# Layer 0's feed-forward stage: dense experts replaced by 39 tiles of routed slots with gathered weights

**Profiler page.** How to read it: one execution, slowest core, us unless ns; L and a number is a source line. 1 busy time by engine, 2 the same in 40 slices (tenths; PEclk the granted TensorE clock), 3 DMA queues, 4 the chain that set the end, 5 groups by cost and what they waited for, 6 DMA issues and landing times.

```text
span 2227.3 us, 35203 instructions
## 1 busy us (share of the span) xinstructions
PE 1897.9 (85%) x12508; PEld 1268.5 (57%) x12508; DVE 1538.0 (69%) x3622; ACT 909.8 (41%) x2081; POOL 559.7 (25%) x681
## 2 busy tenths in 40 slices
PE   6888889999998587888878777777899999987897
PEld 2444435565555466776757555454677677665444
DVE  8888854454434899999984688874556666665557
ACT  2666651111111266566654455423344344433331
POOL 3222200000000233333323545211123233323330
PEclk8999999999999699899998899979999999999879
DMA  4543212000000433333302353207200000000966
GB/s 100 143 121 63 61 26 81 1 0 1 0 1 3 93 76 77 71 77 72 77 28 66 92 159 103 66 1 233 81 16 32 22 14 3 1 1 3 296 201 276
DMA packets 159965, 157.91 MB, mean 71 GB/s; under 512 B 84120, under 2 KB 138656, under 8 KB 155856
## 3 DMA queue, kind: packets, MB, share of 16 engines
q1 hardware_dynamic: 150480, 146.18, 24.0%
q0 software_dynamic: 6144, 8.82, 1.2%
q10 hardware_dynamic: 3168, 0.66, 0.1%
HBM read 103.14 MB, written 60.82 MB: 74 GB/s over the span
## 4 chain that ended last, share of the span: by engine, by line
PE 55%; DVE 31%; issue 7%; ACT 5%; DMA 1%; POOL 1%; ACTq 0%; DVEq 0%; POOLq 0%; SPq 0%
PE psum L984 11%; PE psum L1004 5%; PE psum L3076 5%; PE psum L3002 3%; PE psum L382 3%; DVE sbuf L535 3%; DVE sbuf L1540 3%; PE psum L3069 2%; DVE sbuf L1547 2%; PE psum L3051 2%; PE psum L345 2%; PE psum L3038 1%; PE psum L1903 1%; PE psum L367 1%; DVE sbuf L1569 1%
## 5 line engine op out<-in xcount | busy, mean ns | idle before, releaser
L984 PE MATMUL psum<-sbuf 128*128 128x512 f32 (+1 forms) x544 | 245.7, 594 | 0.0
L182 POOL TENSOR_TENSOR sbuf<-sbuf 128x1 f32<-128x1 f32 x128 | 72.7, 570 | 651.3 <-DVE sbuf L174 651.0
L3381 ACT ACTIVATE sbuf<-psum,sbuf 128x128 f32<-128x128 f32 x256 | 113.8, 454 | 188.3 <-DVE sbuf L3221 188.3
L535 DVE TENSOR_REDUCE sbuf<-psum 128x2 f32<-128x512 f32 x256 | 164.8, 685 | 31.6 <-PE psum L345 30.5
L1678 ACT ACTIVATE sbuf<-psum 128x512 f32<-128x512 f32 x256 | 139.8, 597 | 105.8 <-PE psum L1404 92.3
L1110 DVE SCALAR_TENSOR_TENSOR sbuf<-sbuf,psum 128x512 f32<-128x512 f32 (+1 forms) x68 | 46.8, 688 | 196.9 <-ACT sbuf L1173 196.9
L1173 ACT ACTIVATE sbuf<-psum 128x512 f32<-128x512 f32 (+1 forms) x68 | 40.7, 598 | 309.0 <-PE psum L984 309.0
L984 PEld LDWEIGHTS psum<-sbuf 128*128 128x128 f32 (+1 forms) x544 | 100.0, 187 | 105.6 <-issue 103.1
L682 ACT ACTIVATE sbuf<-psum 128x1024 f32<-128x1024 f32 x128 | 130.7, 1023 | 42.6 <-PE psum L367 35.8
L1004 PE MATMUL psum<-sbuf 128*128 128x256 f32 (+1 forms) x544 | 129.2, 380 | 0.7 <-DVE sbuf L1115 0.7
L345 PE MATMUL psum<-sbuf 112*128 112x256 bf16 x512 | 105.1, 290 | 22.6 <-DVE sbuf L535 17.1
(11 more groups left out here) (396 smaller groups left out, 4425.4 us busy)
## 6 DMA issues: line engine op xcount, KB each, us to landing
l_pair_outputs<-sbuf SPq DMA_DIRECT2D x24, 512.0 KB, 7.3
sbuf<-in_l_gu_pairs SPq DMA_DIRECT2D x32, 384.0 KB, 12.4
sbuf<-l_pair_outputs SPq DMA_DIRECT2D x16, 768.0 KB, 14.7
sbuf<-l_q_parts SPq DMA_DIRECT2D x16, 384.0 KB
l_q_parts<-sbuf SPq DMA_DIRECT2D x64, 96.0 KB, 2.1
sbuf<-l_q_parts SPq DMA_DIRECT2D x32, 192.0 KB
l_k_parts<-sbuf SPq DMA_DIRECT2D x64, 96.0 KB, 2.0
sbuf<-l_k_parts SPq DMA_DIRECT2D x32, 192.0 KB
```

What stands on the lines that cost most here:

```text
L535: dve.tensor_reduce(top3[:, 2 * hp:2 * hp + 2, c], score_bank[v % 2].rearrange("p (j t) -> p j t", j=2), AXX, ALU.max, negate=True).then_i ...
L984: last = pe.matmul(up_bank[v % 2][0:M, n * BANK:(n + 1) * BANK], wn[:, k, fs], xt_t[blk % 2][:, k, :], start=(k == 0), stop=(k == KD - 1))
L3381: last = act.activation(e_t[u % 3][:, j * P:(j + 1) * P], score_bank[:, j * P:(j + 1) * P], ACT.Exp, bias=mt[:, j:j + 1], scale=rq[:, lo + ...
```

**Timings so far.**

| | before |
|---|---|
| device time, median of 3 runs | 2223.92 us (2222.67 to 2229.87) |
| the profiled execution: time, and span of the core | 2228.67 us, 2227.3 us |
| PE busy | 1897.9 us (85%) |
| DVE busy | 1538.0 us (69%) |
| ACT busy | 909.8 us (41%) |
| POOL busy | 559.7 us (25%) |
| costliest group: up products of layer 0's FFN (L984), 544 | 245.7 us |
| down products of layer 0's FFN (L1004), 544 | 129.2 us |
| scatter of layer 3's rows on POOL (L3453), 96 | 95.6 us, 995 ns each |
| chain that ended last, share of PE and of DVE | 55% and 31% |
| bytes read and written in HBM | 103.14 MB and 60.82 MB, 74 GB/s over the span |

**Task.**

```python
router = xf @ gate_w.T
probs = jax.nn.softmax(router.astype(jnp.float32), axis=1)
top_p, top_i = jax.lax.top_k(probs, TOPK)                       # E, TOPK = (8, 2)
combine = jnp.zeros((n, E)).at[jnp.arange(n)[:, None], top_i].set(top_p)
h1 = jnp.einsum('nc,efc->enf', xf, expert_fc1)
h2 = jnp.einsum('nc,efc->enf', xf, expert_fc2)
out_e = jnp.einsum('enf,ecf->enc', jax.nn.silu(h1) * h2, expert_proj)
y = jnp.einsum('ne,enc->nc', combine, out_e)
s1, s2 = xf @ shared_fc1.T, xf @ shared_fc2.T
shared = jax.nn.silu(s1) * s2 @ shared_proj.T
y = y + jax.nn.sigmoid(xf @ shared_gate_w.T) * shared
...
x = x + jnp.tanh(g_xattn[0]) * _L0_xattn_ref(_layernorm(x), ctx_2048, ...)
x = x + jnp.tanh(g_ffn[0]) * _L0_ffn_ref(_layernorm(x), ...)
```

**Change tried.** Layer 0's FFN is divided in two. The shared expert alone stays in the form of before: 704 hidden columns are 6 column tiles a block, 24 in all, and the product with the router's weights and its multiplication are gone; the sigmoid of the shared gate scales the rows when they are added to x (`dve_add_shared`). The norm and routing of blocks 1 to 3 start at column tiles 2, 5 and 8, and each takes five, so that they overlap. Products with a triangle of ones count, for each token and expert, its rank among that expert's tokens (`pe_rank`), and VectorE makes slot numbers from them (`dve_tiles`, `dve_slots`). GpSimd scatters the normed rows, with their weight and pair number, to slots in DRAM (32 scatters of 128 rows). The slots make 39 tiles of 128 rows, each of one expert (4096 pairs fill 32, and seven more cover the remainders of eight experts). For each tile a gather brings the weights of its expert (128 rows of 1216 f32, 622 KB), SP loads the rows of two tiles at a time (264 KB), and the output rows are scattered to DRAM by pair number. When all are stored, each block's pairs are loaded, added and folded into x (`dve_fold`). The slots are cleared by ten DMAs during the attention ahead.

```diff
-HID0 = E0 * F0 + FS0
-NF0 = -(-HID0 // P)
+NF0 = -(-FS0 // P)
+FH0 = F0 // 2
+NTOP0 = NB * P * 2
+NT0 = NTOP0 // P + E0 - 1
+NROW0 = NT0 + 1
+N_CLEAR0 = 10
+DX0 = D + 2
+EW0 = KD * 2 * F0 + 2 * D
+NW0 = 6
+L0_WIDE_AT = 43246
...
+            if 3 <= b < 3 + N_CLEAR0:
+                ffn.sp_clear(b - 3)
...
+    x_slots = m.dram("l0_slot_inputs", [NROW0 * P, DX0], F32)
+    pairs = m.dram("l0_pair_outputs", [NTOP0, D], F32)
...
-    rows = [min(P, HID0 - f * P) for f in range(NF0)]
+    pro_bank, rank_bank = m.bank(0), m.bank(1)
+    rows = [min(P, FS0 - f * P) for f in range(NF0)]
+    ROUTE_AT = {1: 2, 2: 5, 3: 8}
...
+    def routing_at(v):
+        return [(blk, v - at) for blk, at in ROUTE_AT.items() if 0 <= v - at < 5]
...
-    def pe_select(v):
-        blk, f = divmod(v, NF0)
-        if f == 0:
-            pe.wait_ge(*ct_ready.at(blk + 1))
-        if v:
-            pe.wait_ge(*gated.at(v))
-        pe.matmul(sel_bank[0:rows[f]], w.sel[:, f * P:f * P + rows[f]], ct_t[blk % 2], start=True, stop=True).then_inc(*selected.up())
...
+    def pe_rank():
+        n = NB * E0
+        pe.wait_ge(*picked.at(NBLK))
+        pe.wait_ge(*set_ready.at(4))
+        pe.matmul(rank_bank[:, 0:n], before, pick_t, start=True, stop=False, skip_group_check=True)
+        for b in range(NB - 1):
+            pe.matmul(rank_bank[:, (b + 1) * E0:n].rearrange("p (b e) -> p b e", e=E0), ones, pick[:, b:b + 1, :].broadcast_to([P, NB - 1 - b, E0]),
+                      start=False, stop=False, skip_group_check=True)
+        pe.matmul(rank_bank[:, n:2 * n], ones, pick_t, start=False, stop=True, skip_group_check=True).then_inc(*ranked.up())
...
     def pe_program():
         pe_up(2)
-        pe_select(2)
         pe_down(0)
         pe_down(1)
         for v in range(3, NV + 1):
-            blk, f = divmod(v, NF0)
             if v < NV:
                 pe_up(v)
-                pe_select(v)
-            if v:
-                pe_down(v - 1)
-            if blk + 1 < NBLK:
-                if f in (4, 5):
-                    pe_turn_x(blk + 1, f - 4)
-                if f == 6:
-                    pe_router(blk + 1)
-                if f == 12:
-                    pe_turn_combine(blk + 1)
-
-
+            for blk, r in routing_at(v):
+                if r == 2:
+                    pe_turn_x(blk, 0)
+                    pe_turn_x(blk, 1)
+                if r == 3:
+                    pe_router(blk)
+            if v == ROUTE_AT[3] + 5:
+                pe_rank()
+            pe_down(v - 1)
...
-        dve.tensor_tensor(h[0:M], h[0:M], up[0:M, BANK:2 * BANK], ALU.mult).then_inc(*up_read.up())
-        dve.wait_ge(*up_read.at(v + 1))
-        dve.wait_ge(*selected.at(v + 1))
-        dve.tensor_tensor(h[0:M], h[0:M], sel_bank[0:M], ALU.mult).then_inc(*gated.up())
-
-    def dve_add(blk):
-        xs = m.x_all[:, blk * BLK * D:(blk + 1) * BLK * D]
+        dve.tensor_tensor(h[0:M], h[0:M], up[0:M, BANK:2 * BANK], ALU.mult).then_inc(*gated.up())
...
+    def dve_add_shared(blk):
+        share = cuts(blk)["share"]
         dve.wait_ge(*projected.at(NF0 * (blk + 1)))
-        dve.scalar_tensor_tensor(xs, acc, m.gates[:, 4:5], xs, ALU.mult, ALU.add).then_inc(*x_done.up())
-
-    def dve_clear():
-        for a in cs_t:
-            dve.memset(a, 0.0).then_inc(*cleared.up())
-        dve.wait_ge(*cleared.now())
-
-    def dve_select_weights():
-        dve.wait_ge(*sel_in.at(32))
-        dve.tensor_copy(w.sel, sel_f).then_inc(*sel_ready.up())
+        for i in range(BLK):
+            b = BLK * blk + i
+            dve.scalar_tensor_tensor(m.X[b], acc[:, i * D:(i + 1) * D], share[:, i], m.X[b], ALU.mult, ALU.add).then_inc(*x_shared.up())
...
+                dve_add_shared(blk - 1)
+            for blk, r in routing_at(v):
+                if r == 0:
+                    dve_norm_stats(blk)
+                if r == 1:
+                    dve_norm(blk)
+                if r == 3:
+                    dve_router_logits(blk)
+                if r == 4:
+                    dve_router_top(blk)
+                    dve_router_pick(blk)
+            if v == ROUTE_AT[3]:
+                dve_set_before()
+            if v == ROUTE_AT[3] + 5:
+                dve_tiles()
+                dve_slots()
...
+    def pool_scatter(b, k):
+        pool.indirect_dma_start(out=x_slots[:, :], out_offset=bass.IndirectOffsetOnAxis(ap=slot_t[k][:, b:b + 1], axis=0),
+                                in_=rows_t[:, b, k], in_offset=None, bounds_check=NROW0 * P - 1, oob_is_err=False).then_inc(*scattered[k].up(16))
...
-        sp.dma_start(sel_f, A["l0_sel"]).then_inc(*sel_in.up(16))
+        pool.wait_ge(*cleared.at(1 + 16 * N_CLEAR0))
+        pool.wait_ge(*set_ready.at(4))
+        pool.wait_ge(*rows_copied.at(NBLK))
+        for k in range(2):
+            pool.wait_ge(*slots_ready.at(k + 1))
+            for b in range(NB):
+                pool_scatter(b, k)
...
+    def sp_clear(i):
+        n = NROW0 // N_CLEAR0
+        if i == 0:
+            sp.wait_ge(*cleared.at(1))
+        dst = x_slots[i * n * P:(i + 1) * n * P].rearrange("(p r) n -> p r n", p=P)
+        sp.dma_start(dst, zeros.unsqueeze(1).broadcast_to([P, n, DX0])).then_inc(*cleared.up(16))
...
+        def pe_turn(n):
+            pe.wait_ge(*in_of(n))
+            if n >= 2:
+                pe.wait_ge(*x_kept.at(n - 1))
+            for k in range(KD):
+                last = pe.transpose(x_bank[n % 2][:, k * P:(k + 1) * P], xe_t[n % 6][:, k * P:(k + 1) * P], m.ident)
+            last.then_inc(*turned.up())
+
+        def pe_up(n):
+            xT, wn = split_cols(xeT_t[n % 2], KD), split_cols(weights_t[n % NW0][:, 0:KD * 2 * F0], KD)
+            pe.wait_ge(*x_kept.at(n + 1))
+            pe.wait_ge(*weights_of(n))
+            if n >= 2:
+                pe.wait_ge(*gates.at(n - 1))
+            else:
+                pe.wait_ge(*gated.at(NV))
+            for k in range(KD):
+                last = pe.matmul(ups_bank[n % 2][:, 0:2 * F0], xT[:, k], wn[:, k, :], start=(k == 0), stop=(k == KD - 1))
+            last.then_inc(*ups.up())
+
+        def pe_turn_hidden(n):
+            pe.wait_ge(*gates.at(n + 1))
+            if n >= 2:
+                pe.wait_ge(*h_kept.at(n - 1))
+            for j in range(2):
+                last = pe.transpose(h_bank[n % 2][0:FH0, j * P:(j + 1) * P], he_t[n % 2][:, F0 + j * FH0:F0 + (j + 1) * FH0], m.ident)
+            last.then_inc(*h_turned.up())
+
+        def pe_down(n):
+            wn = split_cols(weights_t[n % NW0][:, KD * 2 * F0:], 2)
+            pe.wait_ge(*h_kept.at(n + 1))
+            if n >= 2:
+                pe.wait_ge(*y_kept.at(n - 1))
+            else:
+                pe.wait_ge(*x_shared.at(NB))
+            for j in range(2):
+                last = pe.matmul(down_bank[n % 2][:, 0:D], heT_t[n % 2][:, j * P:(j + 1) * P], wn[0:FH0, j, :], start=(j == 0), stop=(j == 1))
+            last.then_inc(*downed.up())
+
+        def pe_experts():
+            for n in range(NT0 + 3):
+                if n < NT0:
+                    pe_turn(n)
+                if 1 <= n <= NT0:
+                    pe_up(n - 1)
+                if 2 <= n <= NT0 + 1:
+                    pe_turn_hidden(n - 2)
+                if n >= 3:
+                    pe_down(n - 3)
...
+        def dve_tile_gate(n):
+            th, h, up = he_t[n % 2][:, 0:F0], he_t[n % 2][:, F0:2 * F0], ups_bank[n % 2]
+            dve.wait_ge(*tanhs.at(n + 1))
+            dve.scalar_tensor_tensor(th, th, 1.0, up[:, 0:F0], ALU.add, ALU.mult).then_inc(*silus.up())
+            dve.wait_ge(*silus.at(n + 1))
+            if n >= 2:
+                dve.wait_ge(*h_turned.at(n - 1))
+            dve.tensor_tensor(h, th, up[:, F0:2 * F0], ALU.mult).then_inc(*gates.up())
+
+        def dve_keep_hidden(n):
+            dve.wait_ge(*h_turned.at(n + 1))
+            if n >= 2:
+                dve.wait_ge(*downed.at(n - 1))
+            dve.tensor_copy(heT_t[n % 2], h_bank[n % 2][0:FH0, 0:2 * P]).then_inc(*h_kept.up())
+
+        def dve_fold(blk):
+            g, xs = g_t[blk], m.x_all[:, blk * BLK * D:(blk + 1) * BLK * D].rearrange("p (b d) -> p b d", b=BLK)
+            dve.wait_ge(*g_in[blk].at(16))
+            dve.tensor_tensor(g[:, :, 0], g[:, :, 0], g[:, :, 1], ALU.add).then_inc(*m.chain.up())
+            dve.wait_ge(*m.chain.now())
+            dve.scalar_tensor_tensor(xs, g[:, :, 0], m.gates[:, 4:5], xs, ALU.mult, ALU.add).then_inc(*x_done.up())
+
+        def dve_experts():
+            for n in range(NT0 + 3):
+                if n < NT0:
+                    dve_own(n)
+                if 1 <= n <= NT0:
+                    dve_tile_gate(n - 1)
+                if 2 <= n <= NT0 + 1:
+                    dve_keep_hidden(n - 2)
+            for blk in range(NBLK):
+                dve_fold(blk)
+
+        def act_keep(n):
+            act.wait_ge(*turned.at(n + 1))
+            if n >= 2:
+                act.wait_ge(*ups.at(n - 1))
```

(104 more changed lines are left out.)

261 lines of the change are left out of this document (133 added, 128 removed).

**After the run.** New time over old: 0.9631, so faster.

| | before | after |
|---|---|---|
| device time, median of 4 runs | 2224.64 us (2222.67 to 2229.87) | 2144.59 us (2131.89 to 2152.29) |
| profiled execution: time and span | 2228.67 us, 2227.3 us | 2147.24 us, 2145.5 us |
| layer 0's FFN ends (last add to x), in the profile | 713.8 us | 629.5 us |
| span behind it | 1513.5 us | 1516.0 us |
| HBM read and written | 103.14 and 60.82 MB | 131.88 and 75.44 MB |

The ratio is 0.9631, with a 95% interval of 0.958 to 0.9682: 80 us less. In the profiles the end of layer 0's FFN moved by 84 us (713.8 - 629.5). From its first down product to its end the FFN took 368.7 us before (from 345.1) and 288.6 after (from 340.9), which is 80.1 us less; 4.2 us lie ahead of it, and what stands behind it is 2.5 us longer.

What follows compares the result with a forecast made beforehand. TensorE's work was taken to bound layer 0's FFN: shared part to 478 us, 39 tiles with fill 157 us to about 635, exposed tail 16 us to 651 instead of 714. Forecast 2162 us, range 2122 to 2212.

Steps and rivals of the forecast that it cites:

- The step that decides: fewer products: Layer 0's FFN: TensorE's work sets the end (366.3 of 367 us busy); column tiles fall from 68 to 24.
- The sum: Layer 0's FFN ends near 651 us instead of 714, so 63 us fall away, giving 2162 us.
- The shared part: Layer 0's shared expert: from 345 us, 125 us of products plus about 8 of other work, ending near 478.
- A tile's price: Each of 39 expert tiles: 2.8 us of TensorE, 3.9 with row loads landing in an assumed 5; 157 us with fill.
- Transport: Expert tiles: 622 KB of weights and 264 KB of rows each, 3.0 us at 300 GB/s full rate.
- The exposed end: Behind the expert tiles: last scatter, 4 MB of gathered pairs and the folds, 16 us.
- Overlapped routing: Layer 0's shared expert: routing partly covered on VectorE; 32 scatters, about 1 us each from near 412, hidden beneath it.
- The way to the other side: Expert tiles: row loads land in 9 us behind weight gathers, a tile costs 5.9, time about 2240; slower given 0.05.
- The clears in attention: Attention ahead of layer 0's FFN: the clears may cost a few microseconds.

**Why the prediction was right, and where it was off.**

**The step that decides: fewer products.** The prediction said that TensorE's products set the time of layer 0's FFN (366 of 367 us busy), and that 68 column tiles of both products become 24 and 39 small expert tiles. That is what happened: TensorE's busy time in the FFN fell from 366 to 234 us, and the FFN became 80 us shorter. This is the main cause of the 80 us measured (2224.64 to 2144.59). Of that fall about 55 us were given back as TensorE's idle time: 3 us in the shared part, 33 in the tiles and 20 behind them.

**The sum.** The forecast was 2162 us, and 2144.6 is 17 us below it. The FFN was to end at 651 us and ended at 629.5. Of these 21 us the shared part gave 8, the tiles 17, and the exposed end took 4 back; what stands behind the FFN, taken as unchanged, was 2.5 us longer.

**The shared part.** Forecast to end at 478 us, it ended at 470. Four of the eight are an earlier start (340.9 instead of 345.1 for its first down product). This can't be put down to the change: in the twelve profiles of the changed kernel and its variants, whose steps are the same up to there, it lies anywhere from 340.9 to 345.3. The rest is that the forecast allowed 125 us for products and 8 for turning and routing, and the whole took 128 us. With the blocks routed two or five column tiles apart it took 124.9 us.

**A tile's price.** The prediction had 2.8 us of TensorE a tile, and a wait of each pair of tiles for a load that is issued about one tile earlier; with an assumed landing of 5 us that made 3.9 us a tile, and with the filling of the pipeline 157 us. It measured 140 us, or 3.6 a tile. The loop was the real limit: with six instead of three row buffers and nothing else changed, the kernel fell from 2146.8 to 2111.8 us, and the waits for rows were gone. The mechanism was thus right, but its sizes were off in ways that in part cancelled. A pair's wait was to be 5 - 2.8 = 2.2 us and was 1.9 on the mean (32.2 us for 17 loads). The landing was shorter, an estimated 3.8 us on the mean, but a load also had less time before TensorE stood still, 1.9 us and not 2.8 (the load of 478.68 landed at 483.48, and TensorE waited 2.89 of these 4.80 us). The median landing of 3.1 us doesn't show this cost: six landings of 4.8 to 6.3 us made 21.8 of the 32.2 us. And 2.8 us of TensorE came near the 107/39 = 2.7 measured by luck. A tile that waits for nothing takes 2.5 us (98 us for all, with six row and eight weight buffers), mostly because a transpose costs 0.11 us and not 0.15, and a product of 256 columns 0.22 and not 0.24; slower products behind the waits made up the difference.

**What a wait costs beyond itself.** The prediction priced waits at their length. In the changed kernel the tiles' products took 107 us of busy time instead of the 98 of the run in which TensorE hardly waited, so 140 = 98 + 33 of idle time + 9 of slower products. The rows show two parts of the 9. Behind four of the six long waits the granted clock was at 1.2 GHz, half of full, for some 3 us (first a matmul behind its wait, then PE busy, clock, DMA share and GB/s by the microsecond):

```profile
519.86 0.69 PE L1281 MATMUL psum<-sbuf 128*128 128x128 f32 x2 [4.37 <-DMA sbuf<-l_slot_inputs]
```

```profile
518.00:519.00 1.00, 0.00 (x0) 1.00 0.99 382
519.00:520.00 1.00, 0.14 (x1) 0.73 0.83 321
520.00:521.00 1.00, 1.00 (x4) 0.50 0.32 132
521.00:522.00 1.00, 1.00 (x3) 0.50 0.13 53
522.00:523.00 1.00, 1.00 (x5) 0.57 0.00 0
523.00:524.00 1.00, 1.00 (x8) 1.00 0.00 0
```

The four waits were of 4.4, 4.0, 3.1 and 4.3 us; behind the other two long ones, 2.9 and 3.1, and behind all short ones the clock stayed at 1.00. The rows at the lower clock add up to about 6 us of the 9, an estimate. The other 3 come with the stops themselves: with only six of the 39 gathers made the clock was 1.00 throughout, TensorE still stopped at 17 loads for at most 0.9 us, and the same products took 101.9 us. The Trainium skill's page "TensorE: Matmul & The Clock Gate", section "HAM oscillation — how this bites in real kernels", describes waits for DMAs that let the clock fall again and again. This trace agrees in part: it fell behind four of the 17 waits, where the page's kernel has it at every step.

**Transport.** The prediction took 300 GB/s as the full rate and put 3.0 us a tile down to it. With six row and eight weight buffers the kernel carried 316 GB/s over 99 us, at a DMA share of 0.89, and was still not held by it. The bound was near, but it was not the one that acted: the changed kernel carried 218 GB/s.

**The exposed end.** Forecast 16 us, measured 20: from the last down product at about 609 to the first product of layer 1 at 629.7. The four loads of 1 MB took 9.0 us at the median, and the folds 2.5 us each, one behind the other's landing. Putting the last shared block behind the tiles hid most of it and gained nothing (2101.5 us, against 2098.7 with the block ahead and the same six row and eight weight buffers), because TensorE then waited 16.7 us for the first rows.

**Overlapped routing.** The prediction let routing hide on VectorE and the scatters under the shared part. The scatters did hide. Routing did but for 3 us of the shared part, as said above. With the blocks routed five column tiles apart, so that none overlap, the time rose by 21 us (2167.8 against 2146.8): the scatters ended at 480, and TensorE stood idle for 16 us. With two column tiles between them it did not change (2144.5).

**The way to the other side.** The prediction's rival was that rows land in 9 us behind the gathers, a tile costs 5.9 us and the kernel becomes slower (2240 us). One load did take 9.7 us, but it was one of the first three, issued beside the first six gathers before the tiles began, and TensorE did not wait for it. On the path the longest took 6.3 us, and a tile took 3.6.

**The clears in attention.** A few microseconds were allowed for them. The FFN began at 340.9 to 345.3 us in the changed kernels and at 345.1 in the one profile of before, so no cost of theirs is seen; it was not measured by itself.

**What to carry to other kernels.**

When products are cut by routing, count what stands between two steps of the new loop: a buffer freed only at a tile's end puts the next load's whole latency on the path, and the cure is depth, not bandwidth. Size the depth by the longest landing beside the other traffic, and not by the median. Memory that an earlier step has just left (here the scattered rows) paid for six row and two weight buffers, and turned a gain of 80 us into one of 127 (2225.7 to 2098.7 us). And see that producers on a slow engine, here 32 scatters of 1.27 us, end before the work that covers them does.

**What the runs showed of the hardware.**

- Waits cost beyond their length: behind four of six waits of 2.9 to 4.4 us TensorE's granted clock was 0.50 for some 3 us, behind eleven of 0.75 to 1.27 us it stayed at 1.00, and the same tile products took 107 us instead of 98. Stops of at most 0.9 us at a clock of 1.00 still made it 101.9. After 16 us of idle time, with the rows late, the first tiles ran at 0.50.
- More traffic and slower loads, yet a faster kernel: the row loads took 3.1 us at the median at 218 GB/s and 5.1 to 5.3 us at 283 to 316 GB/s, while the time fell by 35 to 46 us.
- An indirect DMA cost GpSimd 0.96 to 1.01 us whether it moved 4864 bytes a row or 1024, by the rows of the kernel after (L1393, gather, 958 ns; L1399, store, 1013 ns; 128 rows each). Scatters in a row followed each other every 1.27 us.
